# Two layers of full attention: the order of scores, weighted sums and projections over head pairs, and their PSUM banks

**Trace summary.** One profiled execution on the slowest core, in us unless ns is written; L12 is line 12 of the kernel. 1 busy time (PEld: TensorE's weight loads), 2 busy tenths in 40 slices (PEclk: granted clock), 3 DMA queues, 4 the chain that ended last, 5 costly groups with the idle time before them and its releaser, 6 DMA issues.

```text
span 470.7 us, 7577 instructions; the slowest of 8 cores (467.3 to 470.7 us)
## 1 busy us (share of the span) xinstructions
PE 440.7 (94%) x2861; PEld 284.4 (60%) x2861; DVE 304.1 (65%) x676; ACT 242.7 (52%) x406; POOL 224.0 (48%) x214
## 2 busy tenths in 40 slices
PE   8889999989899999999889899999999899999886
PEld 5555655579545555644679555555553678877765
DVE  4888634554967777645765867777653766777632
ACT  4456663264566666452263565566553163466622
POOL 6434255232067788885442066778886242100000
PEclk9999999799999999999999999999999999999999
DMA  5247503002510000002300330000000000100000
GB/s 117 69 129 150 155 1 91 0 0 72 171 73 1 0 1 1 1 3 89 91 0 16 112 115 1 0 2 0 1 1 0 2 0 20 51 0 2 1 1 6
DMA packets 11015, 18.20 MB, mean 39 GB/s; under 512 B 1379, under 2 KB 9284, under 8 KB 10308
## 3 DMA queue, kind: packets, MB, share of 16 engines
q1 hardware_dynamic: 10400, 17.46, 12.8%
q10 hardware_dynamic: 548, 0.26, 0.2%
q0 software_dynamic: 32, 0.00, 0.0%
HBM read 16.87 MB, written 0.07 MB: 36 GB/s over the span
## 4 chain that ended last, share of the span: by engine, by line
PE 74%; DVE 9%; ACT 7%; POOL 4%; issue 4%; DMA 1%; SPq 0%; DVEq 0%; ACTq 0%; POOLq 0%
PE ps L1727 11%; PE ps L1708 10%; PE ps L1685 3%; PE ps L1490 3%; PE ps L1612 3%; PE ps L1667 3%; PE ps L1562 3%; PE ps L1930 3%; PE ps L1747 2%; PE ps L1972 2%; PE ps L1948 2%; POOL Psum L609 2%; PE ps L1530 2%; PE ps L2089 2%; PE ps L1616 2%
## 5 line engine op out<-in xcount | busy, mean ns | idle before, releaser
L853 ACT ACTIVATE room<-ps 128x1024 f32<-128x1024 f32 x64 | 65.6, 1025 | 59.8 <-PE ps L1708 31.6
L1256 DVE TENSOR_REDUCE mcol<-ps 128x2 f32<-128x1024 f32 x64 | 77.5, 1219 | 23.9 <-PE ps L1685 23.7
L508 POOL TENSOR_TENSOR rstd<-veps,mhalf 128x2 f32<-128x2 f32 (+1 forms) x22 | 15.3, 694 | 119.1 <-DVE veps L1027 119.0
L609 POOL TENSOR_TENSOR Psum<-Psum,room 128x1024 f32<-128x1024 f32 x28 | 66.8, 2385 | 2.0
L1727 PE MATMUL ps<-room,V 128*64 128x512 f32 x256 | 62.4, 606 | 0.0
L605 POOL TENSOR_TENSOR Psum<-room 128x1024 f32<-128x1024 f32 x16 | 38.1, 2383 | 33.8 <-ACT room L853 19.3
L1490 PE MATMUL ps<-ones_r 128*128 128x512 f32 x121 | 37.8, 438 | 1.1 <-POOL ones_r L491 1.1
L1708 PE MATMUL ps<-QK,KD 64*128 64x512 f32 x192 | 34.0, 431 | 1.6 <-ACT room L853 1.3
L1708 PE MATMUL ps<-QK 64*128 64x512 f32 x192 | 34.4, 408 | 0.9 <-ACT Um L766 0.9
L1727 PEld LDWEIGHTS ps<-room,V 128*64 128x64 f32 x256 | 15.4, 136 | 29.7 <-issue 28.9
L720 ACT ACTIVATE room<-ps 128x1024 f32<-128x1024 f32 (+2 forms) x24 | 21.0, 881 | 15.9 <-PE ps L1562 15.9
(11 more groups left out here) (275 smaller groups left out, 998.9 us busy)
## 6 DMA issues: line engine op xcount, KB each, us to landing
wraw<-in_w_attn SPq DMA_DIRECT2D x3, 1024.0 KB, 6.2
wx<-in_w_cross SPq DMA_DIRECT2D x3, 1024.0 KB, 9.9
wc<-in_w_ctx SPq DMA_DIRECT2D x3, 768.0 KB, 6.6
wf<-in_w_ff SPq DMA_DIRECT2D x3, 768.0 KB, 5.8
wvo_even<-in_w_attn SPq DMA_DIRECT2D x2, 1024.0 KB, 8.4
room<-in_w_attn SPq DMA_DIRECT2D x1, 1024.0 KB, 7.8
wf<-in_w SPq DMA_DIRECT2D x1, 768.0 KB, 5.4
QK<-hTl SPq DMA_DIRECT2D x12, 64.0 KB, 2.0
```

Of the source, the lines that this page charges most:

```text
L609: pool.tensor_tensor(Psum[:, :, :], Psum[:, :, :], Pt[:, c % 2, s, :, :], ALU.add)\
L853: act.activation(Pt[:, c % 2, s, :, :], ps[:, S0:S0 + 2, :], ACT.Exp, scale=SCALE).then_inc(s_exp, 1)
L1256: dve.tensor_reduce(mcol[:, :, t], ps[:, bank:bank + 2, :], X, ALU.max, negate=True).then_inc(d_max, 1)
```

**Timings so far.**

| what | value |
|---|---|
| time, median of 3 (lowest to highest) | 473.32 us (473.27 to 475.34) |
| the profiled execution: time, span | 472.43 us, 470.7 us |
| TensorE matmuls busy | 440.7 us (94%) |
| VectorE busy | 304.1 us (65%) |
| ScalarE busy | 242.7 us (52%) |
| GpSimd busy | 224.0 us (48%) |
| granted TensorE clock, by core | 0.992 to 1.0 |

**Task.**

```python
def _attn(x, ctx, Wq, Wk, Wv, Wo, bo):          # self-attention: ctx is x; n = 512
    q = (x @ Wq).reshape(b, n, 16, 64)
    k = (ctx @ Wk).reshape(b, m, 16, 64)
    v = (ctx @ Wv).reshape(b, m, 16, 64)
    sim = jnp.einsum('bihd,bjhd->bhij', q, k) * 64 ** -0.5
    attn = jax.nn.softmax(sim, axis=-1)
    out = jnp.einsum('bhij,bjhd->bihd', attn, v).reshape(b, n, 1024)
    return out @ Wo + bo
```

**Patch.** The scores of a pair go to two pairs of banks, even key tiles to `S0`, odd ones to `F0`. The key differences are therefore between tiles two apart, and the maxima are added at tiles 0 and 1. All four weighted sums and the denominators of a pair stand in the turn of the next pair. Queries are projected three pairs ahead, keys two pairs ahead as before, and the values in the turn of their own pair. The first row maximum of the next pair moves to the head of the turn; only the first pair of a layer uses `F0` for row maxima. The products with the output weights leave the loop and stand behind it, in the banks `M0` and `M0 + 1`. The orders on ScalarE, VectorE and GpSimd follow.

```diff
-        KD = sb("KD", [128, 2, T - 128], f32r)
-        K_step = sb("K_step", [128, 2, T - 128])
+        KD = sb("KD", [128, RING, T // 2], f32r)
+        K_step = sb("K_step", [128, 2, T // 2])
...
-            return (S0, O_BANK)[i] if i < 2 else X_BANK
+            return (S0, O_BANK, O_BANK)[i] if i < 3 else X_BANK
+
+        def scores_bank(s):
+            return (S0, F0)[s % 2]
+
+        def out_rows_bank(n, k):
+            return (F0 if n == 0 else M0) + k
...
-            return F0 if c % PAIRS < 2 and t % 2 == 1 else M0
+            return F0 if c % PAIRS == 0 and t % 2 == 1 else M0
...
@@ -625,12 +630,16 @@
                 key_steps_lo(l * PAIRS)
                 for i in range(PAIRS):
                     c = l * PAIRS + i
+                    if i == 0:
+                        key_steps_lo(c + 1)
                     key_sum(c, 1)
+                    if i + 2 < PAIRS:
+                        key_steps_lo(c + 2)
+                    if i + 1 < PAIRS:
+                        key_sum(c, 2)
                     if i >= 1:
                         normalise(c - 1)
                     if i + 1 < PAIRS:
-                        key_steps_lo(c + 1)
-                        key_sum(c, 2)
                         key_sum(c, 3)
                     for pair in NEXT_WEIGHTS[i]:
                         weights_lo(l + 1, pair)
...
-                act.activation(Pt[:, c % 2, s, :, :], ps[:, S0:S0 + 2, :], ACT.Exp, scale=SCALE).then_inc(s_exp, 1)
+                act.activation(Pt[:, c % 2, s, :, :], ps[:, scores_bank(s):scores_bank(s) + 2, :], ACT.Exp, scale=SCALE).then_inc(s_exp, 1)
...
@@ -874,20 +883,21 @@
                     c = first + i
                     exps(c, 0)
                     if i == 0:
-                        v_out(c)
+                        key_steps_hi(c + 1)
+                    exps(c, 1)
                     if i + 2 < PAIRS:
                         k_out(c + 2)
-                    exps(c, 1)
-                    if i + 1 < PAIRS:
-                        key_steps_hi(c + 1)
+                    if i == 0:
+                        q_out(c + 2)
+                    if i + 2 < PAIRS:
+                        key_steps_hi(c + 2)
                     if i >= 1:
                         sums_out(c - 1)
                     exps(c, 2)
-                    if i + 2 < PAIRS:
-                        q_out(c + 2)
-                    if i + 1 < PAIRS:
-                        v_out(c + 1)
                     exps(c, 3)
+                    if i + 3 < PAIRS:
+                        q_out(c + 3)
+                    v_out(c)
                     for pair in NEXT_WEIGHTS[i]:
                         weights_hi(l + 1, pair)
 
...
+                dve.tensor_tensor(QK[:, c % RING, KLO, 0:T // 2], ps[:, X_BANK, 0:T // 2],
+                                  QK[:, c % RING, KHI, 0:T // 2].bitcast(f32), ALU.subtract)
+                dve.tensor_tensor(K_step[:, c % 2, :], ps[:, X_BANK, T // 2:T], K_step[:, c % 2, :], ALU.subtract)\
...
@@ -1295,26 +1305,27 @@
                 build_maxima(first)
                 q_rest(first + 1)
                 k_rest(first + 1)
-                maxima(first + 1, 0)
                 for i in range(PAIRS):
                     c = first + i
+                    if i + 1 < PAIRS:
+                        maxima(c + 1, 0)
+                    if i >= 1 and i + 2 < PAIRS:
+                        q_rest(c + 2)
                     if i + 1 < PAIRS:
                         maxima(c + 1, 1)
                     if i + 2 < PAIRS:
                         k_rest(c + 2)
-                    if i + 1 < PAIRS:
-                        maxima(c + 1, 2)
+                    if i == 0:
+                        q_rest(c + 2)
                     if i >= 1:
                         turn_sums(c - 1)
                     if i + 1 < PAIRS:
+                        maxima(c + 1, 2)
                         maxima(c + 1, 3)
                     if i >= 1:
                         inverse_sums(c - 1)
                     if i + 1 < PAIRS:
                         build_maxima(c + 1)
-                    if i + 2 < PAIRS:
-                        q_rest(c + 2)
-                        maxima(c + 2, 0)
                 turn_sums(first + PAIRS - 1)
                 last_normalise(first + PAIRS - 1)
 
...
-                    pe.wait_ge(q_lo, c)
+                    pe.wait_ge(q_lo, c + 1)
...
                 project_lo(i, 1, X_BANK).then_inc(k_ready, 1)
 
             def q_proj(c):
                 i = c % PAIRS
-                if i >= 2:
-                    pe.wait_ge(k_cut, c + 1)
-                if i >= 3:
-                    pe.wait_ge(l_turned, c - 2)
+                if i == 2:
+                    pe.wait_ge(q_lo, c)
+                elif i == 3:
+                    pe.wait_ge(k_cut, c)
+                elif i >= 4:
+                    pe.wait_ge(l_turned, c - 3)
                 project_hi(i, 0, q_bank(i))
                 project_lo(i, 0, q_bank(i)).then_inc(q_ready, 1)
...
                 pe.wait_ge(wvo_loaded[l % 2], 16 * (l // 2 + 1))
                 if i == 0:
-                    pe.wait_ge(q_lo, c + 2)
-                elif i == 1:
-                    pe.wait_ge(v_done, c)
-                elif i >= 2:
-                    pe.wait_ge(o_copied, copied_nth(c - 2))
+                    pe.wait_ge(q_lo, c + 3)
+                else:
+                    pe.wait_ge(o_copied, copied_nth(c - 1))
                 for t in range(TB):
...
-                    if c % PAIRS > 0:
+                    else:
+                        pe.wait_ge(k_hi, c + 1)
...
             def turn_max(c):
                 pe.wait_ge(d_max, 4 * c + TB)
+                if c % PAIRS > 0:
+                    pe.wait_ge(s_exp, 4 * c)
                 pe.transpose(ps[0:D + TB, F1, 0:128], mcol[:, :, :].rearrange("p e r -> p (e r)")[:, 0:D + TB], ident)\
...
+                bank = scores_bank(s)
                 if s == 0:
                     pe.wait_ge(k_cut, c + 1)
                     pe.wait_ge(q_lo, c + 1)
-                if c + s >= 1:
-                    pe.wait_ge(s_exp, 4 * c + s)
-                if s == 1:
+                if c >= 1 or s >= 2:
+                    pe.wait_ge(s_exp, 4 * c + s - 1)
+                if s == 2:
                     pe.wait_ge(kd_lo, c + 1)
                 q = QK[:, c % RING, :, :]
                 low = q[:, KLO, s * 128:(s + 1) * 128]
-                high = q[:, KHI, 0:128] if s == 0 else KD[:, c % 2, (s - 1) * 128:s * 128]
+                high = q[:, KHI, s * 128:(s + 1) * 128] if s < 2 else KD[:, c % RING, (s - 2) * 128:(s - 1) * 128]
                 for n, (k_part, q_part) in enumerate(((high, QHI), (high, QLO), (low, QHI))):
                     for e in range(2):
                         own = slice(D * e, D * e + D)
-                        mm = pe.matmul(ps[:, S0 + e, :], k_part[own, :], q[own, q_part, :], start=n + s == 0,
-                                       stop=n == 2 and s > 0, skip_group_check=True)
-                if s == 0:
+                        mm = pe.matmul(ps[:, bank + e, :], k_part[own, :], q[own, q_part, :], start=n == 0 and s < 2,
+                                       stop=n == 2 and s >= 2, skip_group_check=True)
+                if s < 2:
                     pe.wait_ge(m_built, c + 1)
                     for e in range(2):
                         own = slice(D * e, D * e + D)
-                        mm = pe.matmul(ps[:, S0 + e, :], ones_r[own, :], QM[own, c % 2, :], start=False, stop=True,
+                        mm = pe.matmul(ps[:, bank + e, :], ones_r[own, :], QM[own, c % 2, :], start=False, stop=True,
                                        skip_group_check=True)
...
 
             def weighted(c, s):
-                i = c % PAIRS
                 if s == 0:
-                    pe.wait_ge(v_done, min(c + 2, c - i + PAIRS))
-                    if i == PAIRS - 1:
-                        pe.wait_ge(o_copied, copied_nth(c - 1))
+                    pe.wait_ge(v_done, c + 1)
                 pe.wait_ge(s_exp, 4 * c + s + 1)
...
                                        skip_group_check=True)
                 return mm
 
-            def early_rows(l):
-
-                for place, first, end in ((22, 0, 2), (24, 2, 4), (28, 4, 6)):
-                    yield place
-                    pe.wait_ge(o_norm, l * PAIRS + end)
-                    out_rows(l, range(first, end), 0)
-
             def late_rows(l):
                 pe.wait_ge(o_norm, (l + 1) * PAIRS - 1)
                 out_rows(l, (PAIRS - 2,), 0)
+                out_rows(l, (0, 1), 1)
                 pe.wait_ge(norm_first, l + 1)
                 out_rows(l, (PAIRS - 1,), 0).then_inc(op_ready, 1)
...
@@ -1812,48 +1816,43 @@
                 fold_outputs(l)
                 turn_max(first)
                 pe.wait_ge(u_done, 2 + l)
-                fill = Filler(early_rows(l))
                 for i in range(PAIRS):
```

(93 more changed lines are left out.)

**Outcome.** Slower: a run takes 2.9% more time than it did.

| | before | after |
|---|---|---|
| time, median | 473.32 us | 487.32 us (485.9 to 488.88, 4 runs) |
| ratio to before, 95% interval | 1 | 1.0294 (1.0262 to 1.0325) |
| the profiled execution: time, span | 472.43, 470.7 us | 488.88, 487.2 us |
| matmuls busy | 440.7 us (94%) | 442.4 us (91%) |
| share of the chain: TensorE, VectorE | 74%, 9% | 64%, 24% |

The account below looks back on a forecast made before the run. TensorE was taken to bound the loop; waits on VectorE less saved switching gave +9.6 us, the first pair +1 us a layer, fewer row products about -1: sum +10 us, so 483 us, range 473 to 489.

Parts of the forecast that it names:

- That TensorE bounds the old loop: First full layer's loop before the change: TensorE busy 88.26 of 89.00 us, semaphore waits costing almost nothing.
- Less switching: In each pair, places where the tiling changes fall from six to four, at about 0.2 us each: 0.4 us less.
- the second maxima product: In each pair, one more product with the maxima adds 0.23 us of TensorE work; net with switching some -0.2 us.
- A wait for `QM` of 0.6 us: At the next pair's tile 0 maxima product, VectorE needs 5.2 us against TensorE's 4.6, so TensorE stands 0.6 us.
- one of 0.3 us at the key projection: Key projection waits for a maximum and the queries' rest, 1.9 us against 1.6 us of TensorE work: 0.3 more.
- 0.1 for the turned sums: In each pair, the turned sums add 0.1 us, bringing the added waits to 1.0 us.
- +0.8 us a turn: Waits of 1.0 us less 0.2 us saved, for six pairs of two layers: +9.6 us.
- started VectorE's chain one maximum too early: VectorE's work before the tile 0 maxima product counted from two row maxima: 0.1 + 1.23 + 0.3 + 1.23, then 2.38 us.
- The first pair, +1 us a layer: In each layer's first pair, no weighted sums are left to cover VectorE: +1 us a layer.
- Fewer row products behind the loop, -1 us a layer: Behind each layer's loop, fewer row products give back about 1 us a layer.
- The strongest way to the other side: VectorE's work overlaps better than its order suggests, no wait comes up, leaving 469.5 us; faster by over 0.5% given 0.16.

**Why the forecast of 483 us came out right in direction and short by 4 us.**

The forecast was 483 us within 473 to 489; the kernel took 487.32 us against 473.32. The main cause is VectorE's serial chain in each pair's turn: 12.87 us a turn against 11.91 before. In the new order all weighted sums of a pair stand in one block of TensorE's work, and VectorE idles 2.52 us during it. Then, from the fourth row maximum of the next pair on, that maximum, the inverse sums, `QM`, another maximum and the queries' rest come one behind another, 5.5 us, and TensorE stands for them. TensorE's own work is not the cause: it is 11.51 us a turn in the new order, 0.40 less than before. The proof is in four runs. With 0.87 us of that chain left out (four small reciprocals) the kernel took 475.67 us, 11.7 us less, and a turn 11.96 us, while the same cut in the kernel before left the turns at 11.9 us and took off about 1 us in all (471.79 against 472.84 us), at the end of each layer. With the third row maximum brought between the weighted sums and the inverse sums ahead of the fourth, it took 478.27 us and a turn 12.20 us. With only `QM` put ahead of the inverse sums it took 494.21 us: the wait for `QM` was gone, and one of 1.42 us came up at the next row product.

Step by step:

- That TensorE bounds the old loop, and that waits cost almost nothing there: right. It was busy in all of 76 us inside the loop. In the first and in the last turn of a layer it stood 0.6 us each, for ScalarE and for GpSimd, which the forecast did not count.
- Less switching, 0.4 us a turn, less 0.23 for the second maxima product, net -0.2: right in sign, but too small. TensorE's own work in the new order is 11.51 us a turn, 0.40 less than the 11.91 before. The forecast counted four instead of six places where a product behind another tiling takes 0.43 us instead of 0.23. It did not count that a block of weighted sums has such a cost at its own entry (twice 1.87 us in two blocks, 3.58 in one, so 0.16 for an entry), and that a pair now has one such block instead of two; one of the six places before also took 0.08 us more than the others. The Trainium skill, TensorEngine Tiling (Array Packing), Tiling Modes, says that a change of tiling mode drains TensorE; by that rule, the traces agree, with 0.16 to 0.2 us for a change.
- A wait for `QM` of 0.6 us and one of 0.3 us at the key projection, 1.0 us with 0.1 for the turned sums: right in place, and too small together. The trace has 0.69 and 0.18 us of idle time, but a turn is 12.87 - 11.51 = 1.36 us longer than TensorE's own work. The other 0.49 us are slower products behind each wait and short stands at the fourth row product. In the last two turns, where no key projection comes, the wait for `QM` is 0.96 and 1.19 us.
- Both misses together, +0.8 us a turn became +0.96: the nearness is in part luck, as work 0.2 us smaller and waits 0.36 us larger than forecast cancel for the most part. The forecast also started VectorE's chain one maximum too early: VectorE stood 0.59 us between the third and the fourth maximum, where 0.3 us were put in.
- The first pair, +1 us a layer: TensorE waited 0.56 and 0.98 us for a maximum there, 1.5 us, where the old order had one wait of 0.65 us. The forecast's reason was that no weighted sums cover VectorE; the trace adds that both row products wait for the only pair of banks that row maxima of this pair now have. Another choice of banks was not tried.
- Fewer row products behind the loop, -1 us a layer: this failed. From the first addition to `x` to the second it is 4.27 us before (222.71 to 226.98) and 4.28 after (231.09 to 235.37), because VectorE and GpSimd fill that stretch with the statistics of the first half. The two products moved ahead of the first addition delay it by 0.2 us instead: from the start of the last block of weighted sums to the addition 4.02 us against 3.78.
- The strongest way to the other side, that VectorE's work overlaps and 469.5 us are left: it did not happen. Its premise, that the new order is less work for TensorE, holds. Even without the small reciprocals (475.67 us) the new order is above the old one, but there TensorE still waits 2.8 us in a layer, 1.5 of them in the first pair. Whether an order without these waits would be faster than the old one, no run shows.

On the slowest core of each kernel, the way from the first layer's first maxima product to the second layer's grew from 143.2 to 149.8 us, 6.6 us a layer and 13.1 in two, where the forecast had 4.8 a layer. The largest part of the 4 us it is short is the 1 us a layer that did not come back behind the loop. The rest of the kernel is as long as before where the granted clock is the same (on core 3, at 0.996, 182.7 and 183.0 us outside the two layers); the slowest core had 0.993 before and 0.989 after. The new waits on VectorE make 7.6 us of a layer's, less 1.2 us of old waits on ScalarE and GpSimd, so 6.4 of the 6.6; that TensorE's smaller work and its slower products behind the waits nearly cancel is part of this agreement.

Not settled: what another order of the first pair would give, and what the rows moved behind the loop cost by themselves. Neither was tried alone; the traces bound the second, as TensorE was busy 96.77 us in the first layer after and 96.45 before.

**What to carry to other kernels.**

When work is gathered into a long block on the busiest engine, look at what the other engines can do during the block, and add up what they then have to do serially before the busiest engine goes on: an engine with 65% load can set the pace if its work falls into one half of the turn. A wait shows where a chain surfaces, not which link is too long; moving one link behind the wait may only move the wait. A cut of the same work in the old and the new kernel tells whether it came onto the critical path; read the trace of the old one too, as here the cut took a wait of 0.6 us away at one place of each layer.

**What the runs showed of the hardware.**

Four reciprocals of 32x8 elements take 0.87 us together, 0.22 us from one to the next, where one of 128x16, with eight times the elements, takes 0.24 us: here the number of VectorE's small instructions counts, and hardly their size. The Trainium skill, VectorE: DVE Perf Modes, Rules for kernel authors, advises for chained operations to minimise their number; by that rule the trace agrees, as leaving the four out of the kernel after was worth 11.7 us. That TensorE pays 0.16 us on entry to a block of column-tiled products, hidden in the block's length, was not expected: it shows only when one block of 3.58 us is set beside two of 1.87.
